# Retention written out: q and k of the next batch projected between the chunks of this one

## The diff under test

The order of the items becomes one list over all batches, and every engine's loop is written out. After the first two scores of a batch the rows of the next are turned (xnT), after the third its q is projected, after the fourth its k; qT, qwide and kT exist twice, by parity of the batch. On VectorE the next batch's moments and normalisation move from the third chunk to the start of the batch, between the v items; the previous batch's second moments move from behind the second scores to behind the third, and on TensorE its y is turned ahead of the third scores. Waits are on constants.

```diff
-R_ITEMS = ("q", "q", "k", "k") + ("v",) * 4 + ("score",) * 8 + ("state", "state", "out") + 2 * (
-    ("score",) * 4 + ("state", "state", "out")) + ("xnT", "xnT", "out")
-R_LAST = R_ITEMS[:-3] + R_ITEMS[-1:]
+HPAIR = 2
...
+def r_items(b):
+
+    def score(c):
+        return [("score", b, c, i) for i in range(TT)]
+
+    def state(c):
+        return [("state", b, c, f) for f in range(KT)]
+
+    def ahead(kind):
+        return [(kind, b + 1, f) for f in range(KT)] if b < B - 1 else []
+
+    out = [[("out", b, c)] for c in range(TT)]
+    return ([("v", b, c) for c in range(TT)] + score(0) + score(1) + ahead("xnT") + state(0) + out[0] + score(2) + ahead("q")
+            + state(1) + out[1] + score(3) + ahead("k") + state(2) + out[2] + out[3])
+
+
+R_STREAM = [(kind, 0, f) for kind in ("xnT", "q", "k") for f in range(KT)] + [item for b in range(B) for item in r_items(b)]
+R_AT = {item: n for n, item in enumerate(R_STREAM)}
+R_NTH = [sum((item[0] in R_BY_ACT) == (last[0] in R_BY_ACT) for item in R_STREAM[:n + 1])
+         for n, last in enumerate(R_STREAM)]
...
-        qT = sb("r_qT", [P, KT, T])
-        qwide = sb("r_qwide", [P, KT, HPAIR, T])
+        qT = [sb(f"r_qT{i}", [P, KT, T]) for i in range(2)]
+        qwide = [sb(f"r_qwide{i}", [P, KT, HPAIR, T]) for i in range(2)]
         qg = sb("r_qg", [P, KT, T])
-        kT = sb("r_kT", [P, KT, T])
+        kT = [sb(f"r_kT{i}", [P, KT, T]) for i in range(2)]
         kd = sb("r_kd", [P, TT, D])
 
...
-        def wait_drained(engine, b, upto):
-
-            by_act = R_ITEMS[upto - 1] in R_BY_ACT
-            n = r_drains(by_act, upto if upto > 0 else len(R_ITEMS) + upto)
-            if upto <= 0:
-                n -= R_ACT if by_act else R_VEC
-            if by_act:
-                engine.wait_ge(drained_a, b * R_ACT + n)
-            else:
-                engine.wait_ge(drained_v, b * R_VEC + (KT + n))
+        def wait_drained(engine, item):
+
+            n = R_AT[item]
+            engine.wait_ge(drained_a if item[0] in R_BY_ACT else drained_v, R_NTH[n])
+
+        def read(engine, *item):
+
+            engine.wait_ge(filled, R_AT[item] + 1)
+            return ps[:, R_AT[item] % R_BANKS, :]
...
+            def bank(*item):
+
+                n = R_AT[item]
+                if n >= R_BANKS:
+                    wait_drained(pe, R_STREAM[n - R_BANKS])
+                return n % R_BANKS
...
+            def project(kind, b):
+
+                wait_drained(pe, ("xnT", b, KT - 1))
+                part = 0 if kind == "q" else 1
+                for f in range(KT):
+                    product(ps[:, bank(kind, b, f), :],
+                            lambda l, kk: w_parts[l][:, kk, part * D + f * P:part * D + (f + 1) * P],
+                            lambda r, kk: xnT[r][:, kk, :]).then_inc(filled, 1)
...
+            def output(b, c):
+
+                wait_drained(pe, ("state", b, c - 1, KT - 1) if c else ("score", b, 0, TT - 1))
+                if c == 1:
+                    pe.wait_ge(q_decayed, b + 1)
+                o = bank("out", b, c)
...
-                scores(0)
-                for c in range(1, TT):
-                    scores(c)
-                    if c == 1 and not (isinstance(b, int) and b == 0):
-                        turn_y(b - 1)
-                    states(c - 1)
-                    output(c - 1)
-                if not last:
-                    turn_rows(b + 1, bank)
-                output(TT - 1)
+            def batch(b):
+                for c in range(TT):
+                    values(b, c)
+                    if c == 1 and b:
                         stats(b - 1)
...
+                scores(b, 0)
+                scores(b, 1)
+                if b < B - 1:
+                    turn_rows(b + 1)
+                states(b, 0)
+                output(b, 0)
+                if b:
+                    turn_y(b - 1)
+                scores(b, 2)
+                if b < B - 1:
+                    project("q", b + 1)
+                states(b, 1)
+                output(b, 1)
+                scores(b, 3)
+                if b < B - 1:
+                    project("k", b + 1)
+                states(b, 2)
+                output(b, 2)
+                output(b, 3)
...
-            turn_rows(0, lambda: next(order_of_banks))
+            turn_rows(0)
             pe.wait_ge(rw_split, 1)
             pe.wait_ge(consts, 16 * NCONST)
             pe.wait_ge(past_ready, 1)
-            batch(0)
-            with pe.Fori(1, B - 1) as b:
+            project("q", 0)
+            project("k", 0)
+            for b in range(B):
                 batch(b)
-            batch(B - 1, last=True)
             stats(B - 1)
             turn_y(B - 1)
...
-            def batch(b, first=False, last=False):
-                outs = [k for k, kind in enumerate(R_LAST if last else R_ITEMS) if kind == "out"]
-                keep(b, 0, qT[:, 0, :])
-                widen(b, 0)
-                keep(b, 1, qT[:, 1, :])
-                keep(b, 2, kT[:, 0, :])
-                if not first:
-                    root(3 * b)
-                widen(b, 1)
-                keep(b, 3, kT[:, 1, :])
-                if not first:
-                    root(3 * b + 1)
+            def batch(b):
+                if b < B - 1:
+                    root("norm", b + 1)
+                if b:
+                    root("batch", b - 1)
+                if b < B - 1:
+                    round_rows(b + 1)
+                if b:
                     act.wait_ge(y_ready, b * KT)
-                keep_out(b, outs[0], 0)
-                if not last:
-                    root(2 if first else 3 * b + 2)
-                keep_out(b, outs[1], 1)
-                keep_out(b, outs[2], 2)
-                if not last:
-                    round_rows(b, R_ITEMS.index("xnT"))
-                keep_out(b, outs[3], 3)
-
-            root(1)
+                keep_out(b, 0)
+                if b < B - 1:
+                    keep_q(b + 1)
+                if b:
+                    root("second", b - 1)
+                keep_out(b, 1)
+                if b < B - 1:
+                    keep_k(b + 1)
+                keep_out(b, 2)
+                keep_out(b, 3)
+
+            root("norm", 0)
             act.wait_ge(rw_loaded, 16)
             nc.scalar.activation(w_parts[0][:], wqkv[:], ACT.Copy).then_inc(rw_rounded, 1)
-            round_rows(0, -KT)
+            round_rows(0)
             act.wait_ge(consts, 16 * NCONST)
-            batch(0, first=True)
-            with act.Fori(1, B - 1) as b:
+            keep_q(0)
+            keep_k(0)
+            for b in range(B):
                 batch(b)
-            batch(B - 1, last=True)
-            root(3 * B - 1)
-            root(3 * B)
+            root("batch", B - 1)
+            root("second", B - 1)
...
-                pool.wait_ge(drained_a, b * R_ACT + KT)
+                wait_drained(pool, ("q", b, KT - 1))
+                if b:
+                    pool.wait_ge(filled, R_AT["out", b - 1, TT - 1] + 1)
...
+            def batch(b):
+
+                if b:
+                    batch_moments(b - 1)
+                if b < B - 1:
+                    normalise_moments(b + 1)
+                values(b, 0)
+                values(b, 1)
+                if b < B - 1:
+                    normalise(b + 1)
+                if b:
                     batch_variance(b - 1)
...
+                values(b, 2)
+                values(b, 3)
+                if b:
+                    batch_affine(b - 1)
+                scores(b, 0)
+                scores(b, 1)
+                if b < B - 1:
+                    keep_xnT(b + 1)
+                states(b, 0)
+                output(b, 0)
+                scores(b, 2)
+                if b:
                     second_moments(b - 1)
-                states(0)
-                output(0)
-                if not first:
-                    keep_second(b - 1, roots + 2)
-                scores(2)
-                if not last:
-                    normalise_moments(b + 1)
-                states(1)
-                output(1)
-                if not last:
-                    normalise(b + 1, roots + (1 if first else 3))
-                scores(3)
-                states(2)
-                output(2)
-                if not last:
-                    for f in range(KT):
-                        keep_xnT(b + 1, f, item())
-                output(3)
-                assert k[0] == len(R_LAST if last else R_ITEMS)
+                states(b, 1)
+                output(b, 1)
+                if b:
+                    keep_second(b - 1)
+                scores(b, 3)
+                states(b, 2)
+                output(b, 2)
+                output(b, 3)
...
-            batch(0, 1, first=True)
-            base[0], steps[0] = steps[0], 0
-            before = base[0]
-            with dve.Fori(1, B - 1) as b:
-                base[0] = (b - 1) * R_LINKS + before
-                batch(b, 3 * b - 1)
```

(243 more changed lines are left out.)

22 lines of the change are left out of this document (10 added, 12 removed).

## What the kernel has to compute

```python
B, T, C, NH = (8, 256, 256, 16)          # the kernel's own sizes: B 8, T 512, D 256, 16 heads of 16
...
qkv = x @ W_qkv
q, k, v = jnp.split(qkv, 3, axis=2)
q, k, v = (split_heads(q), split_heads(k), split_heads(v))
decay, gamma = _decay_mask(nh, t, x.dtype)
ret = jnp.einsum('bhtd,bhsd->bhts', q, k) * decay
inner = jnp.einsum('bhts,bhsd->bhtd', ret, v)
cross = jnp.einsum('bhtd,hde->bhte', q, past_kv) * inner_decay
r = inner + cross
...
y = r.transpose(0, 1, 3, 2)
mu = y.mean(axis=(1, 2, 3), keepdims=True)
var = y.var(axis=(1, 2, 3), keepdims=True)
yn = (y - mu) * jax.lax.rsqrt(var + EPS)
yn = yn * gn_weight[None, :, None, None] + gn_bias[None, :, None, None]
...
x = x + _L0_attn_ref(_layernorm(x, axis=-1), ...)      # retention
x = x + _L0_xattn_ref(_layernorm(x, axis=-1), ...)     # cross attention
x = x + _L0_ffn_ref(_layernorm(x, axis=-1), ...)       # experts
```

## Baseline

| | |
|---|---|
| time, median of 3 | 2006.98 us (2005.32 to 2023.22) |
| profiled execution | 2005.74 us, span 2003.9 us |
| busy over the span: PE, DVE, ACT, POOL | 1838.5, 1460.6, 1192.2, 438.8 us |
| granted TensorE clock, mean | 0.954 |
| retention | about 0 to 323 us |
| one batch of the loop, 102.22 to 139.95 | 37.73 us |

### Profiler output for the unedited kernel

How to read it: one execution, slowest core, us unless ns; L and a number is a source line. 1 busy time by engine, 2 the same in 40 slices (tenths; PEclk the granted TensorE clock), 3 DMA queues, 4 the chain that set the end, 5 groups by cost and what they waited for, 6 DMA issues and landing times. The chain is left out here.

```text
span 2003.9 us, 35712 instructions
## 1 busy us (share of the span) xinstructions
PE 1838.5 (92%) x12132; PEld 951.1 (47%) x12132; DVE 1460.6 (73%) x3028; ACT 1192.2 (59%) x2430; POOL 438.8 (22%) x524
## 2 busy tenths in 40 slices
PE   6777877789999999999999999999999999789999
PEld 5655666434434444443443444444444333257875
DVE  5677675667788788778777878877887786375345
ACT  2211212047777777777777777777777777635540
POOL 2110110302211311211221131031122100026675
PEclk8989988569999999999999999999999999899999
DMA  5000002350640532253064062325307300055564
GB/s 191 1 0 0 0 0 64 93 99 2 159 92 1 120 68 65 81 106 66 16 153 84 1 120 67 67 81 106 67 10 157 55 1 2 7 189 148 167 195 128
DMA packets 67405, 151.83 MB, mean 76 GB/s; under 512 B 12384, under 2 KB 39008, under 8 KB 67104
## 3 DMA queue, kind: packets, MB, share of 16 engines
q1 hardware_dynamic: 60432, 131.20, 27.9%
q0 software_dynamic: 6816, 18.62, 3.4%
HBM read 95.82 MB, written 53.23 MB: 74 GB/s over the span
## 5 line engine op out<-in xcount | busy, mean ns | idle before, releaser
L1233 DVE TENSOR_REDUCE x_mx<-x_ps 128x1 f32<-128x512 f32 x1536 | 976.2, 685 | 218.0 <-PE x_ps L983 208.7
L1143 ACT ACTIVATE x_probs<-x_ps 128x512 f32<-128x512 f32 (+1 forms) x1664 | 894.9, 597 | 281.7 <-PE x_ps L1047 275.7
L1047 PE MATMUL x_ps<-x_qst,x_kst 50*128 50x512 f32 (+1 forms) x1664 | 595.6, 453 | 24.3 <-ACT x_probs L1143 22.1
L983 PE MATMUL x_ps<-x_kst,x_qst 48*128 48x512 f32 x1536 | 574.0, 462 | 15.4 <-DMA x_qst<-q_parts 9.0
L1031 PE MATMUL x_ps<-x_probs,x_vst 128*17 128x512 f32 (+1 forms) x3328 | 446.8, 609 | 4.8 <-ACT x_ou L1126 4.8
L983 PEld LDWEIGHTS x_ps<-x_kst,x_qst 48*128 48x128 f32 x1536 | 240.0, 191 | 433.1 <-DVE x_mx L1233 289.8
L1047 PEld LDWEIGHTS x_ps<-x_qst,x_kst 50*128 50x128 f32 (+1 forms) x1664 | 243.0, 183 | 116.7 <-ACT x_probs L1143 111.0
L1170 POOL TENSOR_TENSOR x_vst<-x_v_all,x_bv 128x768 f32<-128x768 f32 x64 | 66.6, 1067 | 387.2 <-ACT x_v_all L1101 308.5
L969 PE MATMUL x_ps<-x_ctxT,x_wk 128*128 128x256 f32 (+1 forms) x448 | 126.2, 409 | 3.9 <-PEq L65 3.9
L1763 POOL DMA_INDIRECT f_xt<-rows_x,f_ids x78 | 78.3, 1004 | 233.9 <-DVE f_ids L1940 196.0
L839 POOL TENSOR_TENSOR x_kp<-x_rest,x_zero 128x256 fp32r<-128x256 f32 (+1 forms) x105 | 59.6, 568 | 285.3 <-ACT x_rest L1121 231.3
(11 more groups left out here) (215 smaller groups left out, 2016.8 us busy)
## 6 DMA issues: line engine op xcount, KB each, us to landing
x_kst<-k_parts SPq DMA_DIRECT2D x192, 200.1 KB, 8.3
k_parts<-x_kp SPq DMA_DIRECT2D x16, 1601.0 KB, 5.7
x_ctxT<-in_ctxT SPq DMA_DIRECT2D x8, 1601.0 KB, 7.1
x_qst<-q_parts SPq DMA_DIRECT2D x192, 64.0 KB, 2.3
sorted_y<-f_yt SPq DMA_DIRECT2D x26, 384.0 KB, 3.1
q_parts<-x_qp SPq DMA_DIRECT2D x8, 1024.0 KB, 4.5
x_all<-in_x SPq DMA_DIRECT2D x8, 512.0 KB, 4.0
rows_x<-f_xn SPq DMA_DIRECT2D x8, 512.0 KB, 8.4
```

Of the source, the lines that this page charges most:

```text
L983: m = pe.matmul(o, qst[mg][rows, pair, t * P:(t + 1) * P], kst[mg][rows, pair, i * 512:(i + 1) * 512], start=True, stop=True)
L1047: pe.matmul(ps[0:w, n % S_BANKS, :], kst[g][rows, pair, c * P:c * P + w], qst[g][rows, pair, :], start=True, stop=True).then_inc(s_filled, 1)
L1143: nc.scalar.activation(probs[0:w, s % (2 * GH), :], ps[0:w, s % S_BANKS, :], ACT.Exp, scale=HD ** -0.5).then_inc(exp_done, 1)
L1233: nc.vector.tensor_reduce(out=mx[:, 2 * pair + half, t, i:i + 1], in_=o, axis=AX.X, op=ALU.max).then_inc(drained_v, 1)
```

## Forecast, written ahead of the run

Retention, 320 of 2004 us, was taken as bound by VectorE and TensorE waiting for each other in turn. Per batch 6.8 us go and 4.9 return; over all batches 20 us, perhaps one more from constants: 1988 us, range 1976 to 2001.

## Timing with the edit

New time over old: 0.9899, so faster.

| | before | after |
|---|---|---|
| time, median | 2006.15 us (6 runs) | 1985.85 us (6 runs, 1979.5 to 1998.09) |
| ratio | | 0.9899, 95% interval 0.9856 to 0.9942 |
| profiled execution, span | 2003.9 us | 1995.9 us |
| end of the retention | 324.24 us | 299.24 us |
| the rest, by subtraction | 1679.7 us | 1696.7 us |

What follows compares the result with a forecast made beforehand.

Steps and rivals of the forecast that it cites:

- a sum of 20 us and perhaps one more: Retention: about 2 us in each of batches 1 to 6, some 3 in batch 0, 5 in the last; constants may add one.
- Projecting ahead: Start of a batch: with the moved norm work, removes VectorE idles of 1.56, 3.58 and 1.69 us, 6.8 us in all.
- The waits given back: New VectorE idle behind the turn of y and the k projection: 5.9 less 1.0, 4.9 us a batch.
- The last states: End of a batch: the k projection stands ahead of the last states, 0.7 us of new VectorE idle.
- The last two outputs: End of a batch: VectorE idles 1.5 and 1.8 us for the two outputs, where 1.04 us was idle before.
- The third scores behind the turn of y: TensorE's 1.61 us turn of y right ahead of the third scores: about 1.9 us of new VectorE idle.
- Net 2 us a batch: Batches 1 to 6: 6.8 us of idle removed, 4.9 us coming back, net about 2 us saved in each.
- Batch 0: First batch of the retention: saves some 3 us, since it has no earlier y to turn.
- The last batch: Last batch of the retention: saves 5 us, since it loses its projections and has none to place.
- Constants in place of registers: Written-out loops: constants in place of loop registers may give a microsecond.
- The other side: Scores held behind late banks, 3 to 4 us more per batch, and straight-line code fetch stalls: 2012 us; slower by over 1%: 0.05.

## Afterwards

### Why the prediction was right, and where it wasn't

Forecast were 1988 us (1976 to 2001), 19 us below the 2006.98 us then known for the kernel before, from a sum of 20 us and perhaps one more. Measured were 1985.85 us, 20.3 us below 2006.15 (ratio 0.9899, 0.9856 to 0.9942), on the border between the outcomes "faster by over 1%" (0.44) and "within 1%" (0.51). The size came out right, in part by luck, and part of what was credited with it was not needed.

**The main cause.** In each batch of the loop before, VectorE idled 5.1 us (1.56 + 3.58) while TensorE projected q and k, and had 3.4 us of work for the next batch's layer norm among the chunks. There TensorE waited behind it: ahead of the fourth scores for VectorE's states, and ahead of the third output for VectorE's fourth scores:

```profile
119.09 1.15 PE L238 MATMUL r_ps<-r_qwide,r_kT 32*128 32x256 f32 x16 [2.17 <-DVE r_state L516]
...
122.54 0.49 PE L256 MATMUL r_ps<-r_qT,r_past_bd 128*128 128x128 f32 x2 [1.66 <-DVE r_probs L505]
```

The time comes from moving this work into that idle time. Shown: with nothing but this work moved to the start of the batch, loops kept and nothing projected ahead, these two waits of TensorE fell to 0.21 and 0.15 us and the retention ended at 299.00 us, against 299.24 us for the whole change and 321.15 and 324.24 us in two profiles of before; the time was 0.9877 (0.9805 to 0.9949) of before. The clock doesn't explain it: its mean over such a batch was 0.90, and 0.95 before.

**Projecting ahead**, together with the moved work, was said to remove 6.8 us of idle per batch. The two do so in the changed kernel, and there projecting ahead is needed: with q and k projected in their own batch again, a wait of 3.58 us for the first v item came back and the retention ended at 316.48 us. But projecting ahead is a second way to the same idle time, not a gain of its own. On top of written-out loops and the moved work it didn't shorten the retention (299.24 us with it, in the changed order, 295.18 us without it), and with the norm work in its old place, which lets the projections start only behind the fourth scores, it made the kernel 1.75% slower (1.0096 to 1.0253): VectorE then waited 4.91 and 4.47 us behind projections.

**The waits given back** were sized well where they were read as durations of TensorE work. The last states: 0.7 us forecast, 0.71 measured. The last two outputs: 1.5 and 1.8, measured 1.31 and 1.67. The third scores behind the turn of y: 1.9, measured 1.14, in part since the turn ran at the full clock there: 1.09 us, not the 1.61 us that it took in the kernel before, at a granted clock of 0.50 to 0.57. The sum held neither the 0.28 us ahead of the fourth scores nor an instruction of VectorE that took 1.26 us in place of 0.21 while one of GpSimd ran. Net 2 us a batch was forecast; a steady batch gained 3.2 (37.73 to 34.55) and the mean of batches 1 to 6 2.7 (37.7 to 35.0).

**Batch 0** was to give 3 us. The two profiles compared first show 3.9 (53.53 to 49.63), but a second profile of before ended batch 0 at 48.69: the change makes it 0.9 us longer, and the first profile had a granted clock of 0.72 to 0.77 in that stretch. Batch 0 now makes the q and k of batch 1 besides its own; TensorE is busy in all 16 us from 34 to 50, and in 12.1 of them in the second profile of before. **The last batch**, which projects nothing, was to give 5 us and gave 4.7 (33.8 to 29.0).

**The luck.** Without the chances of single executions (4.8 us in batch 0 of the first profile, 2.0 us in one batch of the second) the retention of before ends at about 319.3 us, so the change is worth 20.1 us, the forecast's sum. But batch 0 gave 4 us less than forecast and the six batches behind it 4 us more (16.4 in place of 12), and the two errors cancel.

**Constants in place of registers** were put at a microsecond. With the loops alone written out the retention ended at 313.15 us, 6 us before those 319.3. About half of it is a shorter wait of VectorE for the first scores, 1.22 us in each written-out batch where each batch of the loop had 1.69 us or more. Part of the rest is clock: in two of the six batches the second scores ran at full clock and VectorE's wait of 1.03 us ahead of them was gone; whether writing out brings that about was not tested. With the norm work moved, writing out gave 3.8 us (299.00 to 295.18). The time of the kernel with the loops alone written out, 1.0007 (0.9963 to 1.0051) of before, confirms none of this, so its part in the measured gain stays open.

**The other side**, banks that free late and stalls on fetching straight code, cost little: the fourth scores, for which TensorE waited 1.14 us on VectorE's states, left VectorE 0.28 us of idle a batch, and the retention got shorter in both pairs that differ by written-out loops alone (319.3 to 313.15 us, 299.00 to 295.18).

**From the retention to the time.** The retention became 20 us shorter and the median 20.3. In the profiled execution the rest took 17.0 us longer. Over the eight profiles the rest took 1678.7 to 1681.4 us in the three that keep the old order of work (before twice, loops written out alone) and 1694.4 to 1697.3 us in the five with an altered one; the granted clock in the 100 us that begin 1400 us behind the end of the retention was 0.93 in the three and 0.74 to 0.80 in the five. Chance of the execution can do this: with the loops alone written out five executions took 1993.6 to 1997.4 us and five 2010.3 to 2019.4. Whether an altered order makes the longer rest more likely was not shown.

### What to carry to other kernels

When one engine idles while another works, look first for work of the idle engine that stands where others wait for it, and move that into the gap; it may be cheaper than reordering the other engine's work and a second set of buffers, and it can bring all of the same gain, as it did here. Moving the busy engine's block instead only helps if the idle one has work to cover it at the new place. Judge a stage by its own end in the trace when the rest of the program varies by more than the change is worth.

### What the runs showed of the hardware

A VectorE instruction was held by one of GpSimd. The timeline of the changed kernel:

```profile
119.03 2.37 POOL L404 TENSOR_TENSOR r_qg<-r_qT,r_qdecay 128x1024 f32<-128x1024 f32 x1 [22.95 <-PE r_ps L284]
120.17 1.26 DVE L482 SCALAR_TENSOR_TENSOR r_rs<-r_rmv 128x1 f32<-128x1 f32 x1
121.35 0.41 DVE L437 BATCH_NORM_STATS2 r_bst<-x_all 128x6 f32<-128x256 f32 x1
```

The instruction on one column takes 0.21 us in the kernel before, where GpSimd is idle at that moment. Here it takes 1.26 us and ends at 121.43, with GpSimd's at 121.40; it is 1.05 us longer in seven of the eight batches. Whether a batch is longer for it was not tested. VectorE's statistics instruction at 119.80, also inside GpSimd's time, took its usual 0.26 us. With the normalisation alone moved, four of its instructions took 3.26 us for 1.38 while the same GpSimd instruction ran. The Trainium skill, page "SBUF — State Buffer", section "SBUF: two separate sides", says that a GpSimd instruction and a VectorE instruction in a two-port mode, or one with two SBUF inputs if GpSimd's reads SBUF, exclude each other for a whole instruction. The trace agrees for two SBUF inputs (1.26 us for 0.21; r_rmv is read twice, r_qT and r_qdecay by GpSimd); in which mode the normalisation runs, no run here shows.

The granted TensorE clock fell to its lower level, 1.2 GHz, in each of batches 1 to 6 of every kernel. In the changed one:

```profile
119.80:127.00 7.20, 4.57 (x44) 3.72 (x42) 6.94 (x28) 0.22 (x2) 1.60 (x1) 1.00 0.00 0
127.00:134.00 7.00, 3.58 (x24) 2.87 (x25) 5.87 (x15) 0.60 (x2) 1.69 (x3) 0.51 0.01 2
134.00:154.35 20.35, 19.20 (x243) 15.95 (x241) 14.74 (x42) 7.35 (x15) 0.77 (x1) 1.00 0.01 2
```

TensorE had been idle 4.33 us before the second scores at 130.42, which then took 2.09 us; the third, at full clock, took 1.15. The 1.03 us that VectorE waits ahead of its second scores come from this: in batch 0, at full clock, its first eight ran on without a gap, and so they did in the kernel with the loops alone written out at 134.31, where TensorE's second scores took 1.15 us.

```profile
27.08 5.04 DVE L518 TENSOR_TENSOR r_probs<-r_ps,r_decay 128x512 f32<-128x512 f32 x8
```
